# Sliding-window attention in a four-layer kernel: the second query tile's scores as two blocks of 64 queries with 128 keys each, and a new hand-written order

## The chip, the cores and the metric

The kernel runs on the eight cores of one Trainium2 chip, each with its own two of the 16 sequences and no exchange between cores. The time is the device time of the slowest core for one execution, in microseconds (us). Engines: PE is TensorE (matmuls; its weight loads are shown apart as PEld), DVE is VectorE, ACT is ScalarE, POOL is GpSimd, SP issues the DMAs.

## The reference, cut to what matters

Per sequence of 256 tokens and 256 channels, all in fp32:

```python
x = layernorm(x + selective_scan(x))            # 16 states per channel
x = layernorm(x + ternary_ffn(x))               # 1024 hidden, weights rounded to -1, 0, 1
x = layernorm(x + sliding_window_attention(x))  # 16 heads of 16, window 64
x = layernorm(x + gated_ffn(x))                 # 1024 hidden
...
# attention: query i sees the keys i-64 .. i
diff = C + qa[:, None] - ka[None, :]            # C = 64, chunks of 64 queries, 128 keys
mask = (diff >= 0) & (diff <= WINDOW) & (kv_pos >= 0)
attn = softmax(where(mask, q @ k.T * SCALE, -inf))
out = attn @ v
```

## The kernel before, in words

The two sequences (called 0 and 1) go through the stages P (input projections), S (scan), A (ternary feed-forward), B (attention) and C (gated feed-forward). Each engine has one queue of pieces, written out by hand in `ORDER_TEXT`: `0.B.score.2.1@4` in PE's list is sequence 0, stage B, score block 1 of unit 2, in PSUM bank 4. Each engine runs its list in order; semaphores hold a piece back until its inputs are there (`Signal.wait`), and `take` holds a PE piece back until the last holder of its bank is read (`freed`). ACT, DVE, POOL and SP have lists of their own. Nothing is planned at run time.

Stage B of one sequence, in the order of its data:
- `turn`: four PE transposes of the tokens (L1105), `x_hi` rounded by ACT (L756), `x_lo` as the rest on DVE (L910). Products with fp32 precision are made of such high and low parts in the type fp32r.
- `k`, `q`, `v`: 12 matmuls each (L1036). ACT writes the high part of k to partitions 0 to 63 of `k_parts` (L798), DVE the low part to 64 to 127 (L948). q is written twice by ACT (`q_hi`, L792) and its low part by DVE (`q_lo`, L957; its other half of partitions holds zeros, set by POOL at the start). DVE copies v to `Vz` (L967).
- `kx` (POOL or DVE, L538): `Kx` is `k_parts` four times, each time with all but one head's rows set to zero, so that one matmul with q gives the scores of four heads. 16 heads are 4 units.
- `score`, three blocks per unit: block 0 is the first 128 queries with 128 keys and four heads (512 columns); blocks 1 and 2 are the second 128 queries with 192 keys and two heads each (384 columns). Each block is three matmuls: q_lo, q_hi, and the mask added as an identity product in bf16 (L1172 to L1174). DVE takes the maximum (L976), ACT the exps with their sums (L813).
- `ptrans`, three groups of four 128x128 transposes per unit (L1185), copied to `PT0` and `PT1` by ACT (L823) or DVE (L983).
- `rd`: reciprocals of the sums, turned by PE (L1193). `pv`, one per two units: 16 matmuls of 32 output rows, four of them side by side in the array, 256 columns for the first key tile and 128 for the second (L1210; each fp32 matmul is recorded twice). Then `out_proj` and the norm.

While one sequence is in B, the other's A or C pieces stand between. Names in the rows below are those of the profile: `ps` any PSUM bank, `P` and `PT` the probabilities before and after transposition.

```python
nc.tensor.matmul(dst, q_lo[:, u, q0:q0 + P], k_, start=True, stop=False)
nc.tensor.matmul(dst, q_hi[:, u, q0:q0 + P], k_, start=False, stop=False)
nc.tensor.matmul(dst, ident_b[:], m_[:].unsqueeze(1).broadcast_to([P, n, wid]),
                 start=False, stop=True).then_inc(sc.sem, 1)
```

## Time and profile before

| | |
|---|---|
| Median of 3 runs | 186.37 us (185.87 to 186.62) |
| Profiled execution | 185.79 us |
| Span of its slowest core, from first to last instruction | 184.1 us (cores 181.0 to 184.1) |
| PE busy | 153.7 us, 83% of the span |
| DVE, ACT, POOL busy | 143.6, 124.9, 96.1 us |
| Mean granted TensorE clock on that core | 0.907 of 2.4 GHz |

The profile comes from one execution on its slowest core. Busy shares are means over stages that have different limits. A matmul's record is longer than its slot, because neighbouring ones overlap in the pipeline; the distance from one start to the next tells what it costs.

### The profile page before, as it was taken

How to read it: one execution, taken by the hardware profiler on the slowest of the kernel's cores; microseconds unless marked ns; L12 is line 12 of the kernel's file. 1: busy time of each engine (PE TensorE's matmuls, PEld its weight loads, DVE VectorE, ACT ScalarE, POOL GpSimd, SP SyncE). 2: the span in 40 equal slices, each digit the busy share in tenths (PEclk: the TensorE clock that was granted, in tenths of full speed). 3: DMA queues.
4: the chain of work that ended last, by engine and by line, in shares of the span. 5: the costliest groups of instructions: out<-in, count | busy, mean ns of one | idle time of the engine just before them, and what ended most of it. 6: DMA issues, size and time to landing. Idle time of an engine off the chain costs nothing.

```text
span 184.1 us, 3315 instructions; the slowest of 8 cores (181.0 to 184.1 us)
## 1 busy us (share of the span) xinstructions
PE 153.7 (83%) x1122; PEld 132.3 (72%) x1122; DVE 143.6 (78%) x276; ACT 124.9 (68%) x323; POOL 96.1 (52%) x73
## 2 busy tenths in 40 slices
PE   7775376856959598866999999999999999999990
PEld 2334255635949597756997888877869989999990
DVE  0159999997798899978689889897896727478973
ACT  2179689996978889405889989999996642553100
POOL 7302999999899698971078400218910092200031
PEclk9999957655587969997999999999999999999999
DMA  5379959799523279800000000000000000000011
GB/s 112 78 131 146 291 81 275 191 191 294 213 84 91 84 154 334 309 0 4 0 0 2 5 0 0 4 0 0 4 2 0 4 2 0 4 0 0 4 51 63
DMA packets 8672, 14.74 MB, mean 80 GB/s; under 512 B 784, under 2 KB 4560, under 8 KB 8656
## 3 DMA queue, kind: packets, MB, share of 16 engines
q1 hardware_dynamic: 8656, 14.54, 29.6%
q8 instruction: 9, 0.15, 0.3%
q14 instruction: 7, 0.06, 0.1%
HBM read 13.94 MB, written 0.59 MB: 79 GB/s over the span
## 4 chain that ended last, share of the span: by engine, by line
PE 57%; POOL 19%; issue 9%; DVE 8%; ACT 5%; POOLq 1%; DVEq 0%; ACTq 0%
PE ps L1036 27%; POOL hs L495 10%; PE ps L1138 8%; PE ps L1185 6%; PE ps L1210 3%; PE ps L1172 3%; POOL th L495 3%; PE ps L1174 3%; PE ps L1173 3%; PE ps L1013 2%; ACT ps L742 2%; PE ps L1105 1%; POOL hs L486 1%; POOL rstd L688 1%; DVE hs L486 1%
## 5 line engine op out<-in xcount | busy, mean ns | idle before, releaser
L742 ACT ACTIVATE ps<-delta,A_neg 128x255 f32<-128x255 f32 x64 | 27.1, 462 | 3.8 <-DVE hs L873 3.0
L873 DVE TENSOR_TENSOR_SCAN hs<-ps,hs 128x512 f32<-128x512 f32 x24 | 28.3, 1208 | 1.3 <-POOL hs L486 1.3
L1066 PE MATMUL ps<-ident,hs 128*128 128x128 f32 x96 | 19.1, 364 | 8.0 <-POOL hs L495 7.7
L813 ACT ACTIVATE P<-ps,nb 128x128 f32<-128x128 f32 (+1 forms) x64 | 24.5, 411 | 1.2 <-DVE nb L976 1.0
L688 POOL TENSOR_TENSOR rstd<-var_eps,half_neg 128x2 f32<-128x2 f32 (+1 forms) x10 | 6.4, 636 | 33.0 <-DVE var_eps L896 32.7
L1066 PEld LDWEIGHTS ps<-ident,hs 128*128 128x128 f32 x96 | 15.8, 191 | 10.7 <-POOL hs L495 10.3
L538 POOL TENSOR_TENSOR Kx<-k_parts,head 128x1024 fp32r<-128x1024 f32 x6 | 11.4, 1895 | 19.6 <-DVE k_parts L948 15.0
L924 DVE SCALAR_TENSOR_TENSOR th<-th,ps 128x256 f32<-128x256 f32 x32 | 12.9, 414 | 9.1 <-ACT gate L771 7.6
L495 POOL TENSOR_TENSOR hs<-hs,cs 128x1024 f32<-128x1024 f32 x7 | 16.5, 2363 | 0.5 <-DVE hs L873 0.3
L976 DVE TENSOR_REDUCE nb<-ps 128x2 f32<-128x384 f32 (+1 forms) x24 | 13.9, 595 | 2.3 <-PE ps L1174 2.3
L486 POOL TENSOR_TENSOR hs<-du,bs 128x1024 f32<-128x1024 f32 x4 | 9.5, 2372 | 11.0 <-DVE hs L486 11.0
L813 ACT ACTIVATION_READ_ACCUMULATOR P<-ps,nb 128x1 f32 x64 | 14.3, 224 | 0.0
L1138 PE MATMUL ps<-w_down,h_lo 128*128 128x256 f32 x48 | 12.8, 292 | 1.5 <-DVE hid L931 1.4
L769 ACT ACTIVATE th<-ps 128x256 f32<-128x256 f32 x16 | 6.1, 383 | 11.6 <-PE ps L1036 10.5
L1185 PE MATMUL ps<-ident,P 128*128 128x128 f32 x96 | 13.2, 275 | 0.5 <-ACT PT L823 0.3
L1138 PE MATMUL ps<-w_down,h_hi 128*128 128x256 f32 x48 | 12.3, 281 | 0.0
L1185 PEld LDWEIGHTS ps<-ident,P 128*128 128x128 f32 x96 | 10.9, 141 | 1.7 <-issue 1.3
L1036 PE MATMUL ps<-x_lo,w_up 128*128 128x256 f32 x32 | 9.9, 327 | 1.9 <-DVE hid L931 1.9
L1172 PE MATMUL ps<-Kx,q_lo 128*128 128x384 f32 (+1 forms) x24 | 10.8, 450 | 0.0
L1090 PE MATMUL ps<-ident,b_tok 128*128 128x128 f32 x40 | 7.8, 328 | 3.4 <-DVE hs L486 2.0
L1138 PEld LDWEIGHTS ps<-w_down,h_lo 128*128 128x128 f32 x48 | 9.0, 189 | 1.9 <-issue 1.6
L495 POOL TENSOR_TENSOR hs<-hs,gate 128x1024 f32<-128x1024 f32 x4 | 10.0, 2490 | 0.7 <-POOL hs L495 0.3
(176 smaller groups left out, 532.2 us busy)
## 6 DMA issues: line engine op xcount, KB each, us to landing
cs<-bc_rows SPq DMA_DIRECT2D x8, 256.0 KB, 6.1
gate<-bc_rows SPq DMA_DIRECT2D x8, 256.0 KB, 6.5
bs<-bc_rows SPq DMA_DIRECT2D x6, 256.0 KB, 6.4
w_raw<-wupT SPq DMA_DIRECT2D x1, 1024.0 KB, 12.0
w_raw<-wgateT SPq DMA_DIRECT2D x1, 1024.0 KB, 7.8
w_raw<-wdownT SPq DMA_DIRECT2D x1, 1024.0 KB, 12.1
w_gate<-wgT SPq DMA_DIRECT2D x1, 1024.0 KB, 10.4
w_up<-wuT SPq DMA_DIRECT2D x1, 1024.0 KB, 12.5
```

The lines of the kernel that those rows point to most:

```text
L486: eng.tensor_tensor(hs_slots[g % STATES], du[j][:].unsqueeze(1).broadcast_to([P, 2, DH, T]), rows.unsqueeze(2).broadcast_to([P, 2, DH, T]) ...
L495: eng.tensor_tensor(hs_slots[g % STATES], hs_slots[g % STATES], cs[g % SLOTS_C][:].unsqueeze(2).broadcast_to([P, 2, DH, T]), ALU.mult).the ...
L742: last = act.activation(dA[g % len(dA)][:, h, 1:], delta[j][:, h, 1:], ACT.Exp, scale=A_neg[:, h, i:i + 1])
L813: last = act.activation(dst, bank(j, "B", kind, u, b)[:, n * wid:(n + 1) * wid], ACT.Exp, bias=nb[:, u % 2, q, h:h + 1], accum_out=den[:, ...
L873: dve.tensor_tensor_scan(flat, dA[(j * NS + i) % len(dA)].rearrange("p h t -> p (h t)"), flat, 0.0, ALU.mult, ALU.add).then_inc(scn.sem, 1)
L924: dve.scalar_tensor_tensor(m, m, 1.0, pb[:, 0:T], ALU.add, ALU.mult).then_inc(mmd[f].sem, 1)
L976: dve.tensor_reduce(nb[:, u % 2, q, h0:h0 + n], bank(j, "B", kind, u, b)[:, :n * wid].rearrange("p (n w) -> p n w", n=n), AX.X, ALU.max, n ...
L1036: last = nc.tensor.matmul(dst, l, r, start=n == 0, stop=n == len(pairs) - 1)
L1066: last = nc.tensor.matmul(y[:, t * D + h * P:t * D + (h + 1) * P], hs_slots[(j * NP + n) % STATES][:, m, h, t * P:(t + 1) * P], ident[:], ...
L1138: last = nc.tensor.matmul(pb[:, 0:D], l, r, start=q == 0 and n == 0, stop=q == EK // 2 - 1 and n == len(terms) - 1)
L1172: nc.tensor.matmul(dst, q_lo[:, u, q0:q0 + P], k_, start=True, stop=False)
L1185: last = nc.tensor.transpose(pb[:, n * P:(n + 1) * P], x, ident[:])
```

## The change

The first 128 queries keep their block: 128 keys, four heads, 512 columns. The second 128 queries are now one block of 512 columns too: queries 128 to 191 see the keys 64 to 191, and queries 192 to 255 the keys 128 to 255, which is each time 128 keys. Both halves are made in one matmul: `q_second` holds the first 64 queries on partitions 0 to 63 and the other 64 on partitions 64 to 127, each with zeros where the other stands, and `k_parts` and `Kx` get a third dimension: key set 0 (the first 128 keys, high above low), set 1 (the high parts of the two shifted key ranges) and set 2 (their low parts). Per unit:

- scores: q_hi with set 0; then, in one piece, q_lo with set 0 on partitions 0 to 63, the band mask for block 1 on partitions 64 to 127 (`eye_twice`), the mask of block 0, and three products of `q_second`: seven matmuls of 512 columns for three of 512 and six of 384;
- two maxima and 8 exps of 128 columns for 4 of 128 and 4 of 192;
- two groups of four transposes and two copies for three and three. Either engine may copy;
- PV in three key tiles: 128 columns of the first, 64 with the keys 64 to 191 and 64 with the keys 128 to 255. `Vz` gets a third tile for the keys 64 to 191, which two DMAs put together from the other two (`vmid`, on SP behind v);
- k and q are written in more and smaller pieces: k 6 for 2 on ACT and on DVE, q 8 for 4 on ACT and 6 for 2 on DVE.

```diff
-        q_hi = sb("q_hi", [P, UNITS, T], F32R)
-        q_lo = sb("q_lo", [P, UNITS, T], F32R)
-        k_parts = sb("k_parts", [P, UNITS, T], F32R)
-        Kx = sb("Kx", [P, 2, HU, T], F32R)
-        Vz = sb("Vz", [P, TT, H, 2 * HC])
+        q_hi = sb("q_hi", [P, UNITS, P], F32R)
+        q_lo = sb("q_lo", [HALF, UNITS, P], F32R)
+        q_second = sb("q_second", [P, 2, UNITS, P], F32R)
+        k_parts = sb("k_parts", [P, UNITS, 3, P], F32R)
+        Kx = sb("Kx", [P, 2, HU, 3, P], F32R)
+        Vz = sb("Vz", [P, TT + 1, H, 2 * HC])
...
+                elif kind == "vmid":
+
+                    vz.wait(sp_, j, 2)
+                    sp_.dma_start(Vz[0:HALF, TT], Vz[HALF:P, 0]).then_inc(vmid.sem, 16)
+                    sp_.dma_start(Vz[HALF:P, TT], Vz[0:HALF, 1]).then_inc(vmid.sem, 16)
...
                 elif kind == "k":
                     km.wait(act, j, 1)
                     kx.wait(act, j - 1, UNITS)
-                    for half in range(2):
-                        last = act.activation(k_parts[0:64, half::2, :], bank(j, "B", kind)[64 * half:64 * half + 64, :]
-                                              .rearrange("p (g t) -> p g t", g=DH), ACT.Copy)
+                    for odd in range(2):
+                        src = bank(j, "B", kind)[64 * odd:64 * odd + 64, :].rearrange("p (g t) -> p g t", g=DH)
+                        act.activation(k_parts[0:HALF, odd::2, 0], src[:, :, 0:P], ACT.Copy)
+                        for c in range(2):
+                            last = act.activation(k_parts[c * HALF:(c + 1) * HALF, odd::2, 1],
+                                                  src[:, :, (c + 1) * HALF:(c + 1) * HALF + P], ACT.Copy)
                     last.then_inc(kh.sem, 1)
...
+                    keys = [Kx[:, u % 2, :, a] for a in range(3)]
+                    flat = pb[:].rearrange("p (n w) -> p n w", n=HU)
                     if b == 0:
-                        q0, k_, m_, n, wid = 0, Kx[:, u % 2, :, 0:P], mask0, HU, P
+                        nc.tensor.matmul(flat, q_hi[:, u], keys[0], start=True, stop=False)
                     else:
-                        q0, k_, m_, n, wid = P, Kx[:, u % 2, 2 * b - 2:2 * b, T - WIN:T], mask1, 2, WIN
-                    dst = pb[:, :n * wid].rearrange("p (n w) -> p n w", n=n)
-                    nc.tensor.matmul(dst, q_lo[:, u, q0:q0 + P], k_, start=True, stop=False)
-                    nc.tensor.matmul(dst, q_hi[:, u, q0:q0 + P], k_, start=False, stop=False)
-                    nc.tensor.matmul(dst, ident_b[:], m_[:].unsqueeze(1).broadcast_to([P, n, wid]),
-                                     start=False, stop=True).then_inc(sc.sem, 1)
+                        first = bank(j, "B", kind, u, 0)[:].rearrange("p (n w) -> p n w", n=HU)
+                        nc.tensor.matmul(first, q_lo[:, u], keys[0][0:HALF], start=False, stop=False)
+                        nc.tensor.matmul(flat, eye_twice[HALF:P], mask_band.unsqueeze(1).broadcast_to([HALF, HU, P]),
+                                         start=True, stop=False)
+                        nc.tensor.matmul(first, ident_b[:], mask_own.unsqueeze(1).broadcast_to([P, HU, P]),
+                                         start=False, stop=True).then_inc(sc.sem, 1)
+                        for n, (q, k_) in enumerate(((1, 1), (0, 2), (0, 1))):
+                            last = nc.tensor.matmul(flat, q_second[:, q, u], keys[k_], start=False, stop=n == 2)
+                        last.then_inc(sc.sem, 1)
...
+                    tiles = ((0, slice(0, P), PT0, slice(0, P)), (TT, slice(P, P + HALF), PT1, slice(0, HALF)),
+                             (1, slice(P + HALF, T), PT1, slice(HALF, P)))
                     for n in range(2):
-                        for t in range(TT):
+                        for i, (t, cols, probs, qs) in enumerate(tiles):
```

All four lists of `ORDER_TEXT` are written anew, the stages ahead of B too. In stage P, xproj of sequence 0 goes ahead of bcproj. On SP, the raw weights of w_up (`0.S.raw.0`) are issued behind three more row loads, one line of the list before and after:

```diff
-        0.P.rows 0.S.B.2 0.S.C.0 0.S.C.1 0.S.raw.0 0.S.C.2 0.S.C.3 0.S.B.5 0.S.C.4 1.P.rows 0.S.raw.1
+        0.P.rows 0.S.B.2 0.S.C.0 0.S.C.1 0.S.C.2 0.S.C.3 0.S.B.5 0.S.raw.0 0.S.C.4 1.P.rows 0.S.raw.1
```

POOL makes w_gate's low part ahead of sequence 0's Kx (it was on DVE) and one more product of the scan; DVE takes one more low part of the hidden units and three of sequence 1's for one, as well as sequence 1's first Kx, which was POOL's.

PE, the way from sequence 0's last score blocks to sequence 1's k product. Before (`L1105` is the turn, the rows with w_qkv are the k product, `L1185` transposes of probabilities):

```order
L1105 MATMUL ps<-ident,x_tok 128x128 x4
L1185 MATMUL ps<-ident,P 128x128 x4
L1172 MATMUL ps<-Kx,q_lo 128x384
L1173 MATMUL ps<-Kx,q_hi 128x384
L1174 MATMUL ps<-mask,ident_b 128x384
L1185 MATMUL ps<-ident,P 128x128 x4
L1036 MATMUL ps<-x_hi,w_qkv_lo 128x256
```

PE at the same place in the changed kernel (`L1202` are the transposes, `L1186` to `L1195` one unit's scores, `L1121` the turn):

```order
L1202 MATMUL ps<-ident,P 128x128 x4
L1186 MATMUL ps<-Kx,q_hi 128x512
L1202 MATMUL ps<-ident,P 128x128 x4
L1189 MATMUL ps<-Kx,q_lo 128x512
L1190 MATMUL ps<-mask,eye_twice 128x512
L1192 MATMUL ps<-mask,ident_b 128x512
L1195 MATMUL ps<-Kx,q_second 128x512 x3
L1202 MATMUL ps<-ident,P 128x128 x4
L1121 MATMUL ps<-ident,x_tok 128x128 x4
L1052 MATMUL ps<-x_hi,w_qkv_lo 128x256
```

The pieces that stood between the turn and the k product now stand ahead of the turn.

ACT, from sequence 1's turn (`x_hi`) to its first exps, before:

```order
L756 ACTIVATE x_hi<-ps 128x512
L823 ACTIVATE PT<-ps 128x512
L813 ACTIVATE P,den<-ps,nb 128x128 x4
L813 ACTIVATE P,den<-ps,nb 128x192 x2
L798 ACTIVATE k_parts<-ps 64x2x256 x2
L792 ACTIVATE q_hi<-ps 64x2x256 x4
L813 ACTIVATE P,den<-ps,nb 128x192 x2
L823 ACTIVATE PT<-ps 128x512 x3
L829 ACTIVATE rd_ch<-ps 128x256
L823 ACTIVATE PT<-ps 128x512
L813 ACTIVATE P,den<-ps,nb 128x128 x4
```

ACT at the same place in the changed kernel, from the k pieces on (`L819` and `L821` k, `L808` and `L811` q):

```order
L819 ACTIVATE k_parts<-ps 64x2x128
L821 ACTIVATE k_parts<-ps 64x2x128 x2
L819 ACTIVATE k_parts<-ps 64x2x128
L821 ACTIVATE k_parts<-ps 64x2x128 x2
L808 ACTIVATE q_hi<-ps 64x2x128 x2
L811 ACTIVATE q_second<-ps 64x2x64 x2
L808 ACTIVATE q_hi<-ps 64x2x128 x2
L811 ACTIVATE q_second<-ps 64x2x64 x2
L442 ACTIVATE PT<-ps 128x512
L834 ACTIVATE P,den<-ps,nb 128x128 x4
L842 ACTIVATE rd_ch<-ps 128x256
L442 ACTIVATE PT<-ps 128x512 x3
```

Two k and four q instructions have become six and eight; the copies and the last exps of sequence 0 stand behind them as before.

DVE, at the same handoff, before:

```order
L976 TENSOR_REDUCE nb<-ps 128x2
L948 TENSOR_TENSOR k_parts<-ps,k_parts 64x2x256 x2
L983 COPY PT<-ps 128x512
L957 SCALAR_TENSOR_TENSOR q_lo<-ps,q_hi 64x2x256 x2
L983 COPY PT<-ps 128x512
L987 RECIPROCAL rden<-den 128x16
L991 COPY rden_x<-rden 128x256
L976 TENSOR_REDUCE nb<-ps 128x4
```

DVE there in the changed kernel (`L535` is Kx of unit 0):

```order
L962 TENSOR_TENSOR k_parts<-ps,k_parts 64x2x128
L966 TENSOR_TENSOR k_parts<-ps,k_parts 64x2x128 x2
L962 TENSOR_TENSOR k_parts<-ps,k_parts 64x2x128
L966 TENSOR_TENSOR k_parts<-ps,k_parts 64x2x128 x2
L535 TENSOR_TENSOR Kx<-k_parts,head 128x1536
L974 SCALAR_TENSOR_TENSOR q_lo<-ps,q_hi 64x2x128
L978 SCALAR_TENSOR_TENSOR q_second<-ps,q_second 64x2x64 x2
L974 SCALAR_TENSOR_TENSOR q_lo<-ps,q_hi 64x2x128
L978 SCALAR_TENSOR_TENSOR q_second<-ps,q_second 64x2x64 x2
L1015 TENSOR_TENSOR o_ch<-ps,rd_ch 128x256
L1003 RECIPROCAL rden<-den 128x16
L1007 COPY rden_x<-rden 128x256
```

Kx of unit 0 has come to DVE, between k's pieces and q's, and the copies of PT are gone from between them.

## Rows read from the trace of the kernel before

**Rows 1.** The page's head and PE's busy time.

```profile
span 184.1 us, 3315 instructions; the slowest of 8 cores (181.0 to 184.1 us)
...
PE 153.7 (83%) x1122; PEld 132.3 (72%) x1122; DVE 143.6 (78%) x276; ACT 124.9 (68%) x323; POOL 96.1 (52%) x73
```

**Rows 2.** Stage table: stretch, length, busy us (instructions), clock, DMA share, GB/s.

```profile
80.00:92.00 12.00, 8.90 (x59) 8.46 (x60) 8.88 (x21) 6.17 (x9) 2.44 (x4) 0.86 0.01 1
...
104.00:116.00 12.00, 11.60 (x89) 10.19 (x88) 10.51 (x23) 10.85 (x48) 0.69 (x1) 1.00 0.00 1
116.00:128.00 12.00, 11.78 (x127) 8.81 (x126) 9.65 (x19) 11.10 (x40) 5.13 (x3) 1.00 0.01 1
...
140.00:152.00 12.00, 12.00 (x115) 11.08 (x114) 6.46 (x12) 6.61 (x17) 4.83 (x4) 1.00 0.01 2
```

**Rows 3.** PE's timeline: start, length, what, [idle before and releaser].

```profile
84.84 0.55 PE L1036 MATMUL ps<-x_hi,w_qkv_lo 128*128 128x256 f32 x1 [1.62 <-DVE x_lo L910]
...
111.80 0.60 PE L1105 MATMUL ps<-ident,x_tok 128*128 128x128 f32 x4
...
113.91 0.36 PE L1036 MATMUL ps<-x_hi,w_qkv_lo 128*128 128x256 f32 x1
...
121.29 0.48 PE L1172 MATMUL ps<-Kx,q_lo 128*128 128x512 f32 x1
...
140.88 0.36 PE L1036 MATMUL ps<-x_hi,w_gate_lo 128*128 128x256 f32 x1
```

**Rows 4.** The chain that ended last: a score matmul of 384 and of 512 columns.

```profile
102.17 0.18 PE ps L1173
...
103.70 0.24 PE ps L1173
```

**Rows 5.** PE's timeline around sequence 1's first PV.

```profile
136.07 0.34 PE L1174 MATMUL ps<-mask,ident_b 128*128 128x384 bf16 x1
136.33 1.51 PE L1210 MATMUL ps<-PT,Vz 128*32 128x256 f32 x32
137.77 1.09 PE L1185 MATMUL ps<-ident,P 128*128 128x128 f32 x8
138.70 0.60 PE L1105 MATMUL ps<-ident,x_tok 128*128 128x128 f32 x4
139.14 1.91 PE L1185 MATMUL ps<-ident,P 128*128 128x128 f32 x16
```

**Rows 6.** ACT's timeline: two exps, k and q, two neighbours of 256 columns.

```profile
113.41 0.37 ACT L813 ACTIVATE P<-ps,nb 128x128 f32<-128x128 f32 x1
...
113.75 0.38 ACT L813 ACTIVATE P<-ps,nb 128x128 f32<-128x128 f32 x1
...
115.62 1.20 ACT L798 ACTIVATE k_parts<-ps 64x512 fp32r<-64x512 f32 x2
117.05 2.40 ACT L792 ACTIVATE q_hi<-ps 64x512 fp32r<-64x512 f32 x4 [0.23 <-PE ps L1036]
...
143.07 0.38 ACT L769 ACTIVATE th<-ps 128x256 f32<-128x256 f32 x1
143.34 0.39 ACT L771 ACTIVATE gate<-ps 128x256 f32<-128x256 f32 x1
```

**Rows 7.** DVE's timeline: a piece of 256 columns, k, q and Kx.

```profile
94.32 0.42 DVE L931 TENSOR_TENSOR hid<-th,ps 128x256 f32<-128x256 f32 x1
...
116.94 1.39 DVE L948 TENSOR_TENSOR k_parts<-ps,k_parts 64x512 fp32r<-64x512 f32 x2
...
119.68 1.38 DVE L957 SCALAR_TENSOR_TENSOR q_lo<-ps,q_hi 64x512 fp32r<-64x512 f32 x2
...
123.42 1.22 DVE L538 TENSOR_TENSOR Kx<-k_parts,head 128x1024 fp32r<-128x1024 f32 x1
```

**Rows 8.** DMA issues (KB each, us to landing) and ACT's timeline at w_up's sum.

```profile
w_raw<-wupT SPq DMA_DIRECT2D x1, 1024.0 KB, 12.0
...
26.02 1.90 ACT L504 ACTIVATE w_up<-w_raw 128x2048 fp32r<-128x2048 f32 x1
```

338 lines of the change are left out of this document (169 added, 169 removed).

## The prediction

> **What bounds the kernel now.** I read the page's head and the stage table first. PE is the busiest engine (153.7 of 184.1 us), but the average hides two regimes [rows 1]. In the table, PE works 11.60, 11.78 and 12.00 of 12 us from 104 us on, at a granted clock of 1.00, while ACT works 10.85 and 11.10 of 12 in the two attention windows [rows 2]. So behind 85 us the end is set by PE's queue, with ACT only some 8% behind it; what is taken from PE comes off the time only as far as ACT, DVE and the handoffs between them let PE run ahead. Ahead of 85 us the scans and the POOL products set the pace, and PE waits.
>
> Then the timeline of PE, for four dates [rows 3]: sequence 0's k product starts at 84.84 (after a wait of 1.62 for x_lo), sequence 1's turn at 111.80 and its k product at 113.91, its first score at 121.29, and the first product of the last feed-forward stage at 140.88. From there on PE is full to the end. The change is confined to what lies between 84.84 and the last PV, so I forecast how these dates move.
>
> **PE work removed.** Pitches (start to start) count here, since the records overlap. A score matmul of 512 columns takes 0.235 (0.24 in the row), one of 384 takes 0.178 (0.18) [rows 4]. A unit (four heads) costs now 3 x 0.235 + 6 x 0.178 = 1.77 us; after, it has seven matmuls of 512, 7 x 0.235 = 1.65. Two of the seven (q_lo on partitions 0 to 63, the band mask on 64 to 127, in two banks) use half the rows of the array. The trace has no such matmul; the nearest is PV, which uses a quarter of its columns. Its slot runs from 136.07 + 0.18 = 136.25 to the first of the eight transposes, which must start 8 x 0.109 before 138.70, at 137.83: 1.58 us [rows 5]. (0.109 is 16 transposes in 139.14 to 140.88.) Its columns need 2 x (2 x 0.216 + 2 x 0.109) = 1.30, if 256 fp32 columns cost twice the 128 of a transpose; so going to the narrow shape and back costs 0.28. If the half-height pair runs together (-0.235) and pays such a change (+0.28), a unit costs 1.69. That is my value; the bounds are 1.41 (together, no change cost) and 1.93 (one after the other, and the cost), so the eight units save 0.6 us, between -1.3 and +2.9.
>
> The Trainium skill ("TensorEngine Tiling (Array Packing)", Key Properties) says that changing the tiling mode drains the engine while tiles of one mode work independently. The 0.28 us around PV agrees [rows 5]. By its page on TensorE (Part 3, what overlaps) the two halves of the pair would run as one, 0.24 for both, and a unit would be 1.41 plus the drains.
>
> Transposes: 12 per unit become 8, 32 fewer in all, x 0.109 = 3.5 us. PV: 128 + 64 + 64 columns for 256 + 128; if 64 columns cost half of 128, 2 x (2 x 0.109 + 4 x 0.055) + 0.28 = 1.16 us for 1.58, four times 0.42 = 1.7 us (nothing, if a short one costs what a 128-column one does). In sum 5.8 us of PE work.
>
> **Work added and removed elsewhere.** On ACT 32 exps shrink from 192 to 128 columns (these have a pitch of 0.34, their read included [rows 6]) and six of 16 PT copies go; that only eases it. But k and q are now written in pieces. On ACT k was 2 of 512 in 1.20, q 4 of 512 in 2.40 [rows 6]; now k is 6 of 256, q 4 of 256 and 4 of 128. Neighbouring 256-column instructions start 0.27 apart and take 0.38 [rows 6]; I take 0.33: k 2.0, q 2.3. On DVE k was 2 in 1.39, q 2 in 1.38; a 256-column piece takes 0.42 [rows 7], I take 0.38 and 0.25 for 128 columns: k 6 x 0.38 = 2.3, q 2 x 0.38 + 4 x 0.25 = 1.75. Kx grows by half, on DVE from 1.22 to 1.8 [rows 7].
>
> These small costs lie on the chain turn, k, Kx, first score, and the order takes the cover away: PE now has a transposition and a score block between the turn and the k product of sequence 1; after, the k product stands right behind the turn.
>
> **The dates after.** Sequence 0: up to the first score PE has the ffn blocks to do; k and q are 1.6 us longer on DVE, v is moved behind two gates, w_gate's low part leaves DVE for POOL. I find the first score within 0.3 us of today. Up to sequence 1's k product the date is set by the chain down, residual, norm, turn, x_hi, x_lo, of which nothing is shorter; PE's saved work turns into a wait there of about 2 us. I leave the date at 113.9.
>
> From k's start (0), sequence 1: ACT takes k at +1.7 (115.62 - 113.91), done +3.7; DVE k +6.0; Kx, now on DVE, +7.8; q_lo and q_second behind it on the same engine +9.5. The first score goes out at +9.5; it is +7.4 now. PE has 6.0 us of other work there (q, v, four groups of transposes, PV, rd), so it waits some 2 us more. Then to the last score block: 4 x 1.69 + rd 0.22 + PV 1.16 + four groups of transposes 1.75 + the output projection 1.7 = 11.6, at +21.1. ACT needs 32 exps x 0.344 = 11.0 from about +12 and keeps pace. Two groups of transposes, PV and the turn: 0.87 + 1.16 + 0.44, the turn begins at +23.1; from turn to product it is 2.1 us now (111.80 to 113.91) and the rest of the transposes hides under it. The first product of the last stage comes at +25.2, at 139.1 for 140.88: -1.8. Behind it one rd (0.22) has gone and one PV is shorter (0.42): -0.6. The norm, the stores and the tail behind the last matmul keep their work.
>
> **Ahead of 85 us** the order and the DMA queue are changed too. xproj goes ahead of bcproj, so the first scan can start about 1 us earlier; but w_raw for w_up, whose sum ACT takes at 26.02 [rows 8], is issued behind three more row loads and the sum stands earlier in ACT's queue, ahead of the dA that the eighth scan needs. It took 12.0 us to land [rows 8]. I expect the gain at the start to be eaten there, and take 0, with 1.5 us either way.
>
> **Sum:** -1.8 - 0.6 + 0 = -2.4 us: a span of 181.7 for 184.1, an execution of 183.4 for the profiled 185.79, and 184.0 against the median of 186.37, which lies 0.6 above the profiled one. A change of 0.5% (0.93 us) is about what can be told from none. Its own range is 182.4 to 185.4.
>
> **Rivals.**
> 1. All of PE's saving is kept (chance 0.12): 5.8 us from 186.37, 180.6. For it: PE is full from 104 us on. Against: ACT's 10.85 and 11.10 of 12, and the longer chain at sequence 1's k.
> 2. The half-height pair doesn't pack (0.15): a unit costs 1.93, 0.24 more than I took. The four units of sequence 1 lie on the path (+1.0), three of sequence 0 ahead of its down products too (+0.7): 185.7. For it: a PV costs 0.28 beyond its columns.
> 3. Slower, by the pieces (0.16): if a 256-column piece of k or q costs nearer to a 512 one (0.60 on ACT, 0.69 on DVE), each sequence has 18 on the chain to its first score. At 0.12 us more than I took each, that is 2.2 us per handoff, 4.3 for both, 1.9 net: 188.3. It decides from 0.09 a piece (3.3 us).
> 4. The clock falls in the new waits (0.10): in 80 to 92 us it was 0.86 of 2.4 GHz, after a stretch in which PE waited [rows 2, 3]. Another such stretch behind 112 us costs 0.14 x 12 = 1.7 us, which gives 185.7; two give 187.4.
> The forecast itself has 0.47.
>
> **How the numbers follow.** Faster by over 0.5%: nearly all of the forecast (0.44), rival 1 (0.12), a third of rival 2 (0.05), of rivals 3 and 4 some 0.05: 0.66. Slower: most of rival 3, part of 4, and a late w_raw: 0.18. The rest, 0.16, is no change. The range 181.3 to 187.5 takes in all but rival 1's better half and rival 3's worse one.
>
> **What would show it.** PE idle near 112 us and ahead of sequence 1's first score, some 4 us in sum; 64 transposes of P for 96; a score unit of 1.69 us from pitch; PV slots of 1.16; ACT's k at 2.0 and DVE's at 2.3 us; the last stage's first product near 139.1; PE full behind it. Wrong if the pieces cost the old 0.6 each, if POOL's products start later, or if the first score of sequence 0 slips.

## The result, and the profile after

| | before | after |
|---|---|---|
| Median | 186.17 us | 188.11 us |
| Ratio after/before | | 1.0079, 95% interval 1.0054 to 1.0104 |
| Profiled execution | 185.79 us | 188.38 us |
| Span of the slowest core (cores) | 184.1 (181.0 to 184.1) | 186.6 (182.2 to 186.6) |
| PE, DVE, ACT, POOL busy | 153.7, 143.6, 124.9, 96.1 | 147.9, 142.2, 123.8, 106.2 |

The change makes the kernel 0.8% slower; 184.0 was forecast, 1.3% faster. In some executions the cores of one die show a lower granted clock and the time is some per cent longer, whatever the kernel: they are in the medians, here and below, but not in the ratios. The page's head and busy times, to be set against [rows 1]:

```profile
span 186.6 us, 3367 instructions; the slowest of 8 cores (182.2 to 186.6 us)
...
PE 147.9 (79%) x1138; PEld 130.0 (70%) x1138; DVE 142.2 (76%) x278; ACT 123.8 (66%) x336; POOL 106.2 (57%) x76
```

PE is busy for 5.8 us less, as much as the forecast counted, and the span is longer: what PE saved it now waits. The stage table of the slowest core, in the order of [rows 2]:

```profile
80.00:92.00 12.00, 8.64 (x58) 7.96 (x57) 7.31 (x22) 3.42 (x5) 8.42 (x5) 0.86 0.00 1
...
104.00:116.00 12.00, 11.78 (x76) 9.11 (x75) 11.02 (x24) 10.26 (x48) 3.80 (x3) 1.00 0.01 2
116.00:128.00 12.00, 8.28 (x103) 7.42 (x103) 10.00 (x21) 10.87 (x37) 2.20 (x1) 1.00 0.00 1
140.00:152.00 12.00, 11.30 (x167) 10.37 (x166) 8.05 (x18) 8.08 (x29) 2.99 (x3) 1.00 0.01 2
```

Between 116 and 128 us PE works 8.28 us where it worked 11.78, at a full clock on this core. Its timeline has the dates that answer to [rows 3], with the longer waits. Around sequence 1's turn and first score they are 0.22, 1.41, 1.39 and 0.92, 3.9 us in sum, where the kernel before had 0.22:

```profile
87.62 0.36 PE L1052 MATMUL ps<-x_hi,w_qkv_lo 128*128 128x256 f32 x1 [1.61 <-DVE x_lo L923]
...
100.42 0.47 PE L1186 MATMUL ps<-Kx,q_hi 128*128 128x512 f32 x1
...
115.34 0.66 PE L1121 MATMUL ps<-ident,x_tok 128*128 128x128 f32 x4 [0.22 <-DVE x_tok L915]
117.41 0.39 PE L1052 MATMUL ps<-x_hi,w_qkv_lo 128*128 128x256 f32 x1 [1.41 <-DVE x_lo L923]
124.62 0.39 PE L1052 MATMUL ps<-w_qkv_lo,x_hi 128*128 128x256 f32 x1 [1.39 <-ACT PT L442]
127.67 0.46 PE L1186 MATMUL ps<-Kx,q_hi 128*128 128x512 f32 x1 [0.92 <-issue]
...
144.00 0.36 PE L1052 MATMUL ps<-x_hi,w_gate_lo 128*128 128x256 f32 x1 [0.21 <-DVE x_lo L923]
```

One core tells of one core; the execution ends with the slowest, and the cores scatter by 3 to 5 us. So these dates are taken from the timelines of all eight cores, in every run. The distances from the first k product on are remarkably constant. Two of them have a second, longer value (behind the slash, to within 0.4) on the cores whose granted clock had fallen there: sequence 0's first score, with 0.72 to 0.86 in 80 to 92 us on five cores of both kernels, and sequence 1's, with 0.63 to 0.80 in 116 to 120 us on three cores of the changed kernel. In us:

| stretch | before | after | moved | forecast |
|---|---|---|---|---|
| to sequence 0's k product, median (latest) core | 84.39 (85.92) | 85.44 (87.62) | +1.05 (+1.7) | 0 |
| from there to its first score | 10.56 / 12.1 | 11.58 / 13.2 | +1.0 | 0 |
| to sequence 1's k product | 16.96 | 16.98 | 0 | 0 |
| to sequence 1's first score | 7.38 | 10.26 / 10.7 | +2.9 | +2.1 |
| to the last stage's first product | 19.58 | 16.34 | -3.2 | -3.9 |
| to the end | 43.21 | 42.62 | -0.6 | -0.6 |

From sequence 0's k product to the end the other five rows give +0.1 for a forecast of -2.4, and the rest is lost ahead of it. There the first scan starts 1.9 us earlier (12.99 for 14.90, medians of the cores) and the eighth 1.2 us later (27.31 for 26.10). ACT's and DVE's timelines at that place, where [rows 8] had the sum without a wait:

```profile
25.32 1.91 ACT L501 ACTIVATE w_up<-w_raw 128x2048 fp32r<-128x2048 f32 x1 [3.90 <-DMA w_raw<-wupT]
27.14 0.19 ACT L501 ACTIVATION_READ_ACCUMULATOR w_up<-w_raw 128x1 f32 x1
27.23 1.65 ACT L758 ACTIVATE ps<-delta,A_neg 128x255 f32<-128x255 f32 x4
```

```profile
28.19 1.22 DVE L886 TENSOR_TENSOR_SCAN th<-ps,th 128x512 f32<-128x512 f32 x1 [2.26 <-ACT ps L758]
```

ACT waits 3.9 us for a load (3.4 in the median of the cores) ahead of its sum over w_up (L501, `sizes` in its list), and the decay factors (L758, `dA`) that the eighth scan needs stand behind it.

### The profile page after: what moved, and what is told of

It is laid out like the page before. It is cut to its first block, busy times and chain, and to the rows that moved or that the text cites. A ratio compares the mean times of both kernels' runs of the same rounds, so it can differ in the third digit from the quotient of the medians.

```text
span 186.6 us, 3367 instructions; the slowest of 8 cores (182.2 to 186.6 us)
## 1 busy us (share of the span) xinstructions
PE 147.9 (79%) x1138; PEld 130.0 (70%) x1138; DVE 142.2 (76%) x278; ACT 123.8 (66%) x336; POOL 106.2 (57%) x76
## 4 chain that ended last, share of the span: by engine, by line
PE 49%; DVE 16%; issue 11%; POOL 8%; DMA 8%; ACT 6%; SPq 1%; POOLq 0%; DVEq 0%
PE ps L1052 24%; PE ps L1154 9%; DMA w_raw<-wupT 7%; DVE hs L886 4%; PE ps L1082 3%; POOL hs L492 3%; POOL th L492 3%; PE ps L1121 2%; PE ps L1195 2%; PE ps L1029 2%; DVE stats L897 2%; DVE x_tok L915 2%; POOL rstd L704 1%; ACT k_parts L821 1%; PE ps L1106 1%
## 5 line engine op out<-in xcount | busy, mean ns | idle before, releaser
L758 ACT ACTIVATE ps<-delta,A_neg 128x255 f32<-128x255 f32 x64 | 26.9, 464 | 2.7 <-DVE hs L886 2.0
L886 DVE TENSOR_TENSOR_SCAN hs<-ps,hs 128x512 f32<-128x512 f32 x24 | 28.4, 1208 | 0.1
L535 POOL TENSOR_TENSOR Kx<-k_parts,head 128x1536 fp32r<-128x1536 f32 x6 | 16.5, 2747 | 16.1 <-DVE Kx L535 11.3
L834 ACT ACTIVATE P<-ps,nb 128x128 f32<-128x128 f32 x64 | 22.5, 399 | 2.1 <-PE ps L1202 1.5
L1082 PE MATMUL ps<-ident,hs 128*128 128x128 f32 x96 | 17.1, 343 | 3.2 <-POOL hs L492 3.2
L834 ACT ACTIVATION_READ_ACCUMULATOR P<-ps,nb 128x1 f32 x64 | 15.3, 238 | 0.0
L1154 PE MATMUL ps<-w_down,h_lo 128*128 128x256 f32 x48 | 13.5, 303 | 1.2 <-DVE h_lo L524 1.2
L704 POOL TENSOR_TENSOR rstd<-var_eps,half_neg 128x2 f32<-128x2 f32 (+1 forms) x10 | 6.4, 644 | 13.6 <-DVE var_eps L909 13.2
L1154 PE MATMUL ps<-w_down,h_hi 128*128 128x256 f32 x48 | 12.9, 291 | 0.0
L1106 PE MATMUL ps<-ident,b_tok 128*128 128x128 f32 x40 | 7.9, 332 | 5.9 <-DVE hs L483 5.0
L772 ACT ACTIVATE x_hi<-ps 128x512 fp32r<-128x512 f32 x6 | 3.6, 598 | 13.2 <-PE ps L1121 13.2
L886 DVE TENSOR_TENSOR_SCAN th<-ps,th 128x512 f32<-128x512 f32 x8 | 9.6, 1214 | 2.8 <-ACT ps L758 2.8
L996 DVE TENSOR_REDUCE nb<-ps 128x4 f32<-128x512 f32 x16 | 10.9, 684 | 0.6 <-PE ps L1192 0.4
L1106 PEld LDWEIGHTS ps<-ident,b_tok 128*128 128x128 f32 x40 | 5.7, 168 | 7.0 <-issue 6.9
## 6 DMA issues: line engine op xcount, KB each, us to landing
w_raw<-wupT SPq DMA_DIRECT2D x1, 1024.0 KB, 13.2
```

The lines of the kernel that those rows point to most:

```text
L535: eng.tensor_tensor(Kx[:, u % 2].rearrange("p h a k -> p h (a k)"), k_parts[:, u].rearrange("p a k -> p (a k)").bitcast(F32).unsqueeze(1) ...
L758: last = act.activation(dA[g % len(dA)][:, h, 1:], delta[j][:, h, 1:], ACT.Exp, scale=A_neg[:, h, i:i + 1])
L834: last = act.activation((P0, P1)[b][:, u % 2, h], bank(j, "B", kind, u, b)[:, h * P:(h + 1) * P], ACT.Exp, bias=nb[:, u % 2, b, h:h + 1], ...
L886: dve.tensor_tensor_scan(flat, dA[(j * NS + i) % len(dA)].rearrange("p h t -> p (h t)"), flat, 0.0, ALU.mult, ALU.add).then_inc(scn.sem, 1)
L996: dve.tensor_reduce(nb[:, u % 2, b], bank(j, "B", kind, u, b)[:].rearrange("p (n w) -> p n w", n=HU), AX.X, ALU.max, negate=True).then_inc ...
L1082: last = nc.tensor.matmul(y[:, t * D + h * P:t * D + (h + 1) * P], hs_slots[(j * NP + n) % STATES][:, m, h, t * P:(t + 1) * P], ident[:], ...
```

## The experiments

All times are medians; the ratio is to the kernel before on the same chip, with its 95% interval.

### Which half of the order costs: the front or the attention

Two complementary kernels. In the first, all five lists (ACT, DVE, PE, POOL and SP; it is five that were written anew) up to sequence 0's attention are those of before, the rest is as changed; in the second the reverse. In the list of SP:

```diff
-        0.P.rows 0.S.B.2 0.S.C.0 0.S.C.1 0.S.C.2 0.S.C.3 0.S.B.5 0.S.raw.0 0.S.C.4 1.P.rows 0.S.raw.1
+        0.P.rows 0.S.B.2 0.S.C.0 0.S.C.1 0.S.raw.0 0.S.C.2 0.S.C.3 0.S.B.5 0.S.C.4 1.P.rows 0.S.raw.1
```

> The changed kernel with the order of all five lists up to sequence 0's attention taken from the kernel before (the stages P, S and A of sequence 0, and the loads), and the attention and everything behind it as changed. Theory: the changed order at the front costs, because w_raw for w_up lands later and the ternary weights and a low part stand later in the queues; sequence 0's k product then comes back from 85.44 (median of the cores) to 84.4 us, and the time falls by about 1 us, from 188.1 to 187.1 or a little below. Rival: the later date of the k product is scatter between executions, or comes from the new constants that POOL sets at the start; then the date stays at 85.4 and the time at 188.1. What lies between the k product of sequence 0 and the end should in both cases be 98.3 us, as in the changed kernel.

> The complement: the kernel before, with the changed kernel's order up to sequence 0's attention and its loads. Theory: k product of sequence 0 at 85.4 instead of 84.4, and the time 187.2 for 186.2. Rival (scatter or constants): 84.4 and 186.2. If POOL's earlier start (1.6 us) were worth something, it would be below 186.2.

Measured: 185.64 us (0.9988, 0.9961 to 1.0015) and 188.22 us (1.0112, 1.0078 to 1.0146). Sequence 0's k product starts at 83.5 us (latest core 84.9) and at 84.9 (86.9). The front's order costs 0.9 to 1.1%, 1.7 to 2.1 us, twice what the median of the cores says: its later dates scatter more, and the slowest core counts. A single execution is a weak witness here: with the same front the median core's date was 84.4 in the kernel before and 83.5 in this one. Over four executions of each front (before, e1, e7, e8; after, e2, e3, e4) it averages 83.7 and 84.8, the latest core's 84.9 and 86.8. The attention change with all behind it is worth 0.12 to 0.33%, which neither interval tells from nothing.

### The wait for the load

Two cures, each one move in the changed kernel: the load of w_raw ahead of three row loads again (as in the SP diff above, alone), or ACT's sum behind three more dA, in ACT's list:

```diff
-0.S.dA.6 1.P.ln 0.S.sizes.0 0.S.dA.7 0.S.dA.8 1.P.relu 0.S.dA.9 0.S.dA.10
+0.S.dA.6 1.P.ln 0.S.dA.7 0.S.dA.8 1.P.relu 0.S.dA.9 0.S.sizes.0 0.S.dA.10
```

> The changed kernel with one load moved: w_raw for w_up is issued ahead of the three row loads again. Theory: in the changed kernel ScalarE waits 3.4 us (median of the cores) for w_raw ahead of the sum, and the dA of the eighth scan stands behind that sum, so that the scan starts at 27.3 us although the first one started 1.9 us earlier than before the change. Issued 2.3 us earlier, w_raw lands by 22 to 23 us: the wait falls to under 1.3 us, the eighth scan starts at 24.3 to 25.3, sequence 0's k product at 83.5 to 84.5 instead of 85.4, and the time is 185.8 to 186.8. Rival: the front loses its time further back, where GpSimd waits for the ternary weights' low parts; then the eighth scan comes early but k stays at 85.4 and the time at 188.1. If all of the earlier start is kept, 184.6.

> The changed kernel with one instruction moved instead: ScalarE's sum over w_up goes behind the dA of the tenth scan, as before the change; the load stays late. Theory: the same wait is now behind the dA that the scans need next, so the eighth scan starts at 24.3, one with a later number waits about 1 us less than the 3.1 us lost now; k product at 83.7 to 84.7, time 186.0 to 187.0. Rival as for the load: k at 85.4, time 188.1.

Measured: 185.65 us (0.9963, 0.9924 to 1.0002) and 184.63 us (0.9928, 0.9896 to 0.9960). With the sum moved, ACT's timeline shows no wait at it:

```profile
24.63 1.90 ACT L501 ACTIVATE w_up<-w_raw 128x2048 fp32r<-128x2048 f32 x1
26.43 0.19 ACT L501 ACTIVATION_READ_ACCUMULATOR w_up<-w_raw 128x1 f32 x1
26.52 4.20 ACT L758 ACTIVATE ps<-delta,A_neg 128x255 f32<-128x255 f32 x10
```

The eighth scan starts at 24.0 us (expected 24.3), sequence 0's k product at 82.5 (latest core 83.5), 2.9 us earlier than in the changed kernel. The load lands as late as ever (median of the cores 24.2 us, 24.4 in the changed kernel); moving one sum behind three dA takes 1.5% off, about 2.8 us, more than expected. With the load moved instead, the median of the cores is even 0.6 us better at the k product (81.96), but one core is at 85.9, and it decides. In both the rival, k at 85.4 and 188.1 us, is refuted: the time was lost at this wait.

### The handoffs: where the later first scores come from

In the changed kernel, ACT's k of sequence 0 stands behind the turned tokens of sequence 1. One swap on ACT (`1.A.turn.0 0.B.k` to `0.B.k 1.A.turn.0`):

> The changed kernel with one move: on ScalarE sequence 0's k goes ahead of the rounding of sequence 1's turned tokens, as it stood before the change. Theory: k waits there for a turn of which it needs nothing; ScalarE starts it about 2 us earlier, VectorE's k follows at once, and the first score of sequence 0 comes 1.0 us nearer to its k product (11.6 or 13.1 us behind it become 10.6 or 12.1). If that is kept, 187.1; if the chain through sequence 1's down products, which has 0.5 us more on it, decides sequence 1's k product, it is lost again and the time stays at 188.1. Rival: the 18 pieces of k and q make the first score late; then it moves by less than 0.3 us.

Measured: 187.76 us (1.0094, 1.0058 to 1.0131), as slow as the changed kernel, and the first score came 12.46 us behind the k product instead of 11.58, later, not earlier. Both the theory and its rival fell: sequence 1's hidden blocks, which stand ahead of the score on PE, now waited for x_lo (1.67 us on PE's timeline).

The second handoff, seen on ACT and DVE of the changed kernel (against [rows 6, 7]):

```profile
119.14 0.38 ACT L819 ACTIVATE k_parts<-ps 64x256 fp32r<-64x256 f32 x1 [0.63 <-PE ps L1052]
119.42 0.76 ACT L821 ACTIVATE k_parts<-ps 64x256 fp32r<-64x256 f32 x2
120.20 0.38 ACT L819 ACTIVATE k_parts<-ps 64x256 fp32r<-64x256 f32 x1
120.48 0.76 ACT L821 ACTIVATE k_parts<-ps 64x256 fp32r<-64x256 f32 x2
```

```profile
121.27 0.42 DVE L962 TENSOR_TENSOR k_parts<-ps,k_parts 64x256 fp32r<-64x256 f32 x1 [1.10 <-ACT k_parts L821]
121.71 0.85 DVE L966 TENSOR_TENSOR k_parts<-ps,k_parts 64x256 fp32r<-64x256 f32 x2
122.57 0.43 DVE L962 TENSOR_TENSOR k_parts<-ps,k_parts 64x256 fp32r<-64x256 f32 x1
123.01 0.87 DVE L966 TENSOR_TENSOR k_parts<-ps,k_parts 64x256 fp32r<-64x256 f32 x2
123.91 1.76 DVE L535 TENSOR_TENSOR Kx<-k_parts,head 128x1536 fp32r<-128x1536 f32 x1
125.70 0.42 DVE L974 SCALAR_TENSOR_TENSOR q_lo<-ps,q_hi 64x256 fp32r<-64x256 f32 x1
```

A row of six pieces on ACT, then one on DVE, then Kx and q: nothing overlaps. Two ways to make them overlap. One hands k over in two halves (`k_high` counts 2 per sequence), on the kernel with the old front:

```diff
-                    last.then_inc(kh.sem, 1)
+                        last.then_inc(kh.sem, 1)
...
-                    kh.wait(dve, j, 1)
                     for odd in range(2):
+                        kh.wait(dve, j, odd + 1)
```

> The changed attention with the front of before (185.64 us when run), and VectorE starts k's low parts when ScalarE has the first three of its six pieces, not all six. Theory: the many small pieces, one engine after the other, are what the first score of each sequence waits for; VectorE starts 1.05 us earlier in both handoffs, sequence 1's first score comes 9.2 us behind its k product for 10.25, sequence 0's 1.05 nearer too. If both are kept the time is 183.6, if only sequence 1's is (sequence 0's first score hides behind other work of PE), 184.6. Rival: ScalarE's and PE's own work is the limit behind the handoff (ScalarE's exps, v's bank), and the first product of the last stage does not move; the time stays at 185.6. Kept out of the sum: both engines now read the same bank at a time.

Measured: 185.13 us (0.9948, 0.9921 to 0.9974), 0.4% below the same kernel without it, with intervals that just overlap. Sequence 1's first score comes 9.20 us behind its k product on five cores, as expected, but 10.37 on three whose granted clock had fallen (0.69 to 0.94 in 116 to 120 us). The last stage's first product follows 25.8 us behind the k product on the five (26.6 without the change) and 27.1 on the three. Sequence 0's first score did not move (11.60), which is the next question but one.

The other gives sequence 1's first Kx to POOL (2.75 us, beside DVE's q) and its second to DVE:

> The changed kernel with sequence 1's first Kx made by GpSimd (as before the change) and its second by VectorE behind q. Theory: VectorE does k's low part, Kx and q in a row, 2.6 + 1.8 + 1.9 us, and the first score waits for the sum; with GpSimd's 2.75 us beside q's 1.9 the first score comes 0.9 to 1.0 us earlier (10.25 us behind the k product becomes 9.3), and as PE is full behind it the time falls by as much, to 187.2. Rival: PE is behind by v's bank and its copies on ScalarE, and ScalarE's 32 exps are the limit up to the last stage; then the first score moves, but the first product of the last stage does not, and the time stays at 188.1.

Measured: 189.61 us (1.0229, 1.0185 to 1.0274), worse than either prediction of it. On three cores the first score came at 9.34, as the theory had it, and the last stage 30.4 us behind the k product; on five at 10.4 and 27.2. On one of the three, all engines' timelines:

```profile
124.12 1.76 DVE L535 TENSOR_TENSOR Kx<-k_parts,head 128x1536 fp32r<-128x1536 f32 x1 [0.95 <-issue]
...
126.27 2.75 POOL L535 TENSOR_TENSOR Kx<-k_parts,head 128x1536 fp32r<-128x1536 f32 x1 [2.24 <-PE ps L1195]
...
126.53 2.63 DVE L1007 COPY rden_x<-rden 128x256 f32<-128x256 f32 x1
...
129.22 0.44 PE L1210 MATMUL ps<-ident,rden_x 128*128 128x128 f32 x2 [2.27 <-DVE rden_x L1007]
129.59 1.94 PE L1228 MATMUL ps<-PT,Vz 128*32 128x128 f32 x48
```

The copy of 256 columns, 0.29 us where no POOL product runs, lasts from 126.53 until 129.16, just past the end of POOL's product (129.02). PE waits 2.3 us for it, and the PV behind it takes 1.94 us for 1.09: the clock has fallen (0.86 in 128 to 140 us on this core). DVE's own Kx, above, had stood 0.95 us until POOL's first Kx was over (124.04). The test, on the kernel with both cures: the copy ahead of Kx.

```diff
-1.S.high2.2 1.B.k 1.B.kx.0 1.B.q 0.B.pv.0 0.B.rden.1 1.B.score.0.0
+1.S.high2.2 1.B.k 1.B.q 0.B.rden.1 1.B.kx.1 0.B.pv.0 1.B.score.0.0
```

> As e9_both, with sequence 1's first Kx on GpSimd and its second on VectorE, as in e4_kx_pool, but with the broadcast copy of the reciprocals put ahead of VectorE's Kx. In e4_kx_pool that copy took 2.65 us instead of 0.29 on the three cores where it began under GpSimd's third Kx, PE then waited 2.3 us, the clock fell, and the last stage came 30.4 us behind the k product instead of 27.2. Theory: VectorE's copy and GpSimd's product hold each other off; moved away from the third Kx it takes at most 0.9 us, no core shows 30.4, and the first score, at 8.3 behind k, is worth up to 0.9 us: 183.2 to 184.1. Rival: the copy was slow for another reason, and PE's wait comes back on some cores; the time is 186 or more, as in e4_kx_pool.

Measured: 184.66 us (0.9909, 0.9877 to 0.9941). The copy takes 0.29 us on every core and no core shows 30.4; the first score comes at 9.1 at best, where 8.3 was expected, and the stretch behind it takes 17.0 instead of 16.6, so that this order gives nothing over the one without it. That the copy is held by the product is shown, the gain of 0.9 us isn't there. The same hold stands in the changed kernel, on every core and at a smaller price: the copy of 0.48 us begins 0.33 us ahead of the end of POOL's product (125.80 + 2.75 = 128.55).

```profile
125.80 2.75 POOL L535 TENSOR_TENSOR Kx<-k_parts,head 128x1536 fp32r<-128x1536 f32 x1 [11.29 <-DVE Kx L535]
...
128.22 0.48 DVE L1007 COPY rden_x<-rden 128x256 f32<-128x256 f32 x1
```

The Trainium skill ("SBUF — State Buffer", two separate sides) says that VectorE and GpSimd share a pair of ports by an exclusive lock, held for a whole instruction, and that VectorE needs it in its two-port modes or, against a GpSimd instruction that reads SBUF, with two inputs in SBUF. The trace agrees in the copies of 2.63 and 0.48 us and in the Kx that began 0.08 us behind POOL's.

### Does the half-height pair run together

q_lo (partitions 0 to 63) and the band mask (64 to 127) parted by the full-height mask of block 0, on the kernel with the old front:

```diff
                         nc.tensor.matmul(first, q_lo[:, u], keys[0][0:HALF], start=False, stop=False)
-                        nc.tensor.matmul(flat, eye_twice[HALF:P], mask_band.unsqueeze(1).broadcast_to([HALF, HU, P]),
-                                         start=True, stop=False)
                         nc.tensor.matmul(first, ident_b[:], mask_own.unsqueeze(1).broadcast_to([P, HU, P]),
                                          start=False, stop=True).then_inc(sc.sem, 1)
+                        nc.tensor.matmul(flat, eye_twice[HALF:P], mask_band.unsqueeze(1).broadcast_to([HALF, HU, P]),
+                                         start=True, stop=False)
```

> The changed attention with the front of before (185.64 us when run), and the two matmuls of half height apart: the full-height mask of block 0 now stands between q_lo (partitions 0 to 63) and the band mask (64 to 127). Theory: the pair runs together for 0.235 us and pays about 0.26 for the change of shape to half height and back, which gives the 1.67 us of a unit; apart they cost two slots and two such changes, 2.17 us a unit, 4.0 us of PE work for eight units; four of them and three of sequence 0 lie on the path, so the time rises by 1.5 to 3.5 us, to 187.1 to 189.1. Rival: the pair never ran together, and a change of shape costs nothing; then a unit has 7 x 0.235 = 1.65 us in either order and the time stays at 185.6.

Measured: 188.96 us (1.0157, 1.0124 to 1.0190), 3.3 above the same kernel with the pair together. One unit from its q_hi to the transposes behind it, together (the changed kernel) and apart:

```profile
132.68 0.48 PE L1186 MATMUL ps<-Kx,q_hi 128*128 128x512 f32 x1
133.09 0.49 PE L1189 MATMUL ps<-Kx,q_lo 64*128 64x512 f32 x1
133.09 0.39 PE L1190 MATMUL ps<-mask,eye_twice 64*128 64x512 bf16 x1
133.51 0.39 PE L1192 MATMUL ps<-mask,ident_b 128*128 128x512 bf16 x1
133.55 1.04 PE L1195 MATMUL ps<-Kx,q_second 128*128 128x512 f32 x3
134.43 0.60 PE L1202 MATMUL ps<-ident,P 128*128 128x128 f32 x4
```

```profile
131.48 0.48 PE L1186 MATMUL ps<-Kx,q_hi 128*128 128x512 f32 x1
131.89 0.50 PE L1189 MATMUL ps<-Kx,q_lo 64*128 64x512 f32 x1
132.32 0.39 PE L1190 MATMUL ps<-mask,ident_b 128*128 128x512 bf16 x1
132.64 0.39 PE L1192 MATMUL ps<-mask,eye_twice 64*128 64x512 bf16 x1
132.96 0.97 PE L1195 MATMUL ps<-Kx,q_second 128*128 128x512 f32 x3
133.76 0.60 PE L1202 MATMUL ps<-ident,P 128*128 128x128 f32 x4
```

1.75 us together, 2.28 apart: +0.53, expected 0.50. The pair starts at one moment and shares a slot, and a step from full to half height or back has a pitch of 0.41 and 0.42 us where 0.235 is usual: 0.17 to 0.18 for each change of height. A unit is 7 x 0.235 - 0.235 + 2 x 0.17 = 1.75. Apart, seven slots and four changes make 2.28 with 0.16 a change. Had the pair never shared a slot, the two orders would ask for 0.05 and 0.16 a change, which don't fit together. Three units ahead of sequence 1's k product move that stretch by 1.5 us. The four behind its first score move theirs by 1.6, not 2.1: the turn, which waited 0.5 us for x_tok in the changed kernel, doesn't wait here.

### Both cures, and the first score of sequence 0

First the sum is moved and k handed over in two halves, in the changed kernel; then two moves are tried on top of it: v ahead on PE (`0.B.q 0.B.v 1.A.ffn.0.0`), and ACT's rd.1 behind sequence 1's first two score pieces:

> The changed kernel with the two cures together: ScalarE's sum over w_up behind the dA of the tenth scan, and VectorE's k started at ScalarE's third piece. Theory: the two lie in different stretches and add up: k product of sequence 0 at 82.5 (as with the sum moved alone), sequence 1's first score 9.2 us behind its k product, its first last-stage product 25.8 behind it for 26.6; time 184.63 - 0.5 = 184.1, faster than both kernels. Rival: with the earlier front the cores' scatter in sequence 0 decides the slowest core, and nothing is added: 184.6.

> As e9_both, with one more move: on PE sequence 0's v stands ahead of sequence 1's first two hidden blocks, as before the change. Open is why sequence 0's first score comes 1.0 us later behind its k product than before (11.6 for 10.6 on the cores whose clock doesn't fall). Theory: PE comes to the third hidden block before VectorE's six pieces have let go of k's bank; with v ahead the blocks start 1.6 us later and don't meet it: 11.2, and the time 0.3 us below e9_both. Rival: VectorE's queue (12 pieces of k and q ahead of the gates) holds back the later blocks, whichever bank it is; then 11.6 and no change, or worse, as v's copy stands behind two gates.

> As e9_both, with ScalarE's copy of the turned reciprocals (rd.1 of sequence 0) behind the exps of sequence 1's first unit. In the changed kernel ScalarE sits idle 2.4 us for it while the maxima of the first block are there. Theory: ScalarE's exps, 11 us in 16.3, set the pace from the first score to the last stage; started 1 us earlier they bring the last stage's first product 0.3 to 0.6 us nearer: 183.6 for 184.1. Rival: PV's output waits for this copy and holds VectorE's queue, which makes the next maxima late; then it gets slower by up to 1 us.

Measured: 184.41 us (0.9906, 0.9870 to 0.9942); 184.97 (0.9898, 0.9852 to 0.9944); 184.89 (0.9922, 0.9898 to 0.9946). The second cure can't be told beside the first (0.2%), nor can the two moves. v ahead leaves the first score at 11.60, to 0.01 us. rd.1 behind makes the stretch behind the first score 17.2 for 16.6, as its rival had it: DVE waits at PV's output, ahead of the next maxima.

```profile
128.17 0.42 DVE L1015 TENSOR_TENSOR o_ch<-ps,rd_ch 128x256 f32<-128x256 f32 x1 [2.55 <-ACT rd_ch L842]
```

A date that doesn't move when its supposed cause is moved hangs on something else. PE's blocks waited for k's and q's PSUM banks, held until DVE has done the pieces. On PE's timeline this is a wait ahead of a hidden block, for k's in the changed kernel and for q's with both cures:

```profile
91.84 0.39 PE L1052 MATMUL ps<-x_lo,w_up 128*128 128x256 f32 x1 [0.30 <-DVE k_parts L966]
```

```profile
92.79 0.39 PE L1052 MATMUL ps<-x_lo,w_up 128*128 128x256 f32 x1 [0.38 <-DVE q_second L978]
```

So these blocks went to other banks (`1.A.ffn.0.2@4` to `@1`, `0.4@2` to `@4`, `0.6@1` to `@2`); and, apart, the PT copy of unit 2 ahead of sequence 1's q on ACT, since v's product waits for its bank; and all together:

> As e9_both, with other PSUM banks for sequence 1's hidden blocks 2, 4 and 6 (1, 4 and 2 for 4, 2 and 1; the two halves of the down product change banks with them). Bank 1 lies idle there, while block 2 waits for k's bank and block 4 for q's, which VectorE lets go at 9.3 us behind the k product, two blocks (2.1 us) ahead of the first score. Theory: k and q in small pieces, 2.1 and 2.7 us on ScalarE for 1.2 and 2.4, hold q's bank longer, and that alone puts the first score at 11.6; with the banks exchanged it comes at 10.6 to 10.9 on the cores whose clock doesn't fall, and the time falls by up to 0.8 us, from 184.4 to 183.6. Rival: the blocks wait for ScalarE's and VectorE's work on the blocks before them, not for the banks; then 11.6 and no change.

> As e9_both, with ScalarE's copy of the turned probabilities 2.0 ahead of sequence 1's q. PE's v product waits 1.1 us for the bank that this copy empties. Theory: the wait goes, the first score of sequence 1 comes 9.2 us behind the k product on all cores instead of 9.2 on three and 10.4 on five, and the time falls by 0.3 to 1.0 us. Rival: the upper level is the clock's alone, fallen in the wait for x_lo ahead of the k product; then both levels stay, and the time too.

> The cures of e9_both, e13_banks and e14_pt_early together. Theory: they add up, 184.4 - 0.8 - 0.5 = 183.1. Rival: the slowest core is set by the scatter of the front and the clock, and nothing under 184.0 is seen.

Measured: 184.71 us (0.9881, 0.9828 to 0.9935), 186.47 (1.0004, 0.9982 to 1.0027), 186.75 (1.0018, 0.9992 to 1.0043). The PT copy can't go ahead: its place in PT is free only when PV 0 has read it, and PV 0 stands behind q on PE. ACT then waits in front of q, and sequence 1's first score comes at 11.8 on six of eight cores, for 9.2 to 10.4:

```profile
117.09 0.60 ACT L442 ACTIVATE PT<-ps 128x512 f32<-128x512 f32 x1 [1.88 <-PE ps L1228]
```

The other banks alone (184.71 us) took PE's waits for k's and q's away, and sequence 0's first score still came at 11.60, now with a wait of its own and with a name on it:

```profile
92.57 0.47 PE L1186 MATMUL ps<-Kx,q_hi 128*128 128x512 f32 x1 [0.66 <-DVE Vz L988]
```

`0.B.score.0.0@0` takes the bank of `0.B.v@0`, and DVE copies v behind k, q and two gates. So v to bank 1, the score to q's bank, and the blocks around them dealt anew:

```diff
-        1.A.ffn.0.1@7 0.B.v@0 1.A.ffn.0.2@4 1.A.ffn.0.3@5 1.A.ffn.0.4@2 1.A.ffn.0.5@3 0.B.score.0.0@0
+        1.A.ffn.0.1@7 0.B.v@1 1.A.ffn.0.2@0 1.A.ffn.0.3@5 1.A.ffn.0.4@3 1.A.ffn.0.5@4 0.B.score.0.0@2
```

> As e9_both, with the PSUM banks of v, the hidden blocks and the first score dealt anew, so that no block waits for k's or q's bank and the first score takes q's bank, not v's. Theory: what puts the first score at 11.6 us behind the k product is that VectorE comes late to k, q and v, one behind the other, while their banks are wanted; with none wanted it comes at 10.8 to 10.9 on the cores whose clock doesn't fall, and the down products and sequence 1's k product move with it: 0.7 us, time 183.7 for 184.4. Rival: the order of VectorE's and GpSimd's work on Kx and the maxima puts it at 11.6 in any case, or the clock's scatter between cores hides it: no change of the time.

Measured: 184.01 us (0.9870, 0.9826 to 0.9913), the lowest of all kernels here, though its interval overlaps that of the same kernel with the old banks (0.9906). The first score comes at 10.79 on the cores with a full clock: three banks in a row held it, each hiding the next. But the way to sequence 1's k product is 17.6 us instead of 17.0 now, as a later unit's score waits for POOL's Kx, and 28.4 us between the two k products is hardly less than 28.6:

```profile
100.06 0.50 PE L1186 MATMUL ps<-Kx,q_hi 128*128 128x512 f32 x1 [0.56 <-POOL Kx L535]
```

### The attention change on its own

The attention of before behind the changed and cured front, twice:

> The kernel before with the changed kernel's front and the sum over w_up put back behind the dA of the tenth scan: the old attention behind the cured front, to be set against e6_sizes_late (184.63), which has the new attention. Theory: attention and everything behind it are worth -0.5 us as with the old front, so this runs at 185.1, and the cured front alone is worth -1.3 us. Rival: the new attention is worth nothing or costs, by the later first scores; then 184.6 or less.

> The same kernel as e16_old_att (the attention of before behind the cured front), to be set against e6_sizes_late with 184.63. Theory: the new attention is worth 0.5 us, so 185.1 (the one undisturbed run of e16 gave 185.61). Rival: it is worth nothing: 184.6.

Measured: 185.43 us (0.9940, 0.9905 to 0.9975) in the second; the first gave one comparable time, 185.61, and no ratio. So the new front without its wait is worth 0.6%, 1.1 us, and the new attention behind it (0.9928) 0.12%, 0.2 us, inside the intervals. It also shows the wait once more: the same one move of the sum takes the old attention from 1.0112 to 0.9940, 1.7%, as it took the new one from 1.0079 to 0.9928.

## Why the prediction was wrong

Two steps failed, and each cost about 2 us of the 3.9 between the forecast (-2.4) and the result (+1.5).

The first is "Ahead of 85 us ... I expect the gain at the start to be eaten there, and take 0". The place was named and nearly the mechanism: w_raw issued behind three more row loads, the sum earlier in ACT's queue, ahead of the dA that the eighth scan needs. But the earlier start and the later load were set against each other as if they cancelled, without working out either. On the slowest core of before the load was issued at 9.84, landed 12.0 us later [rows 8] at 21.8, and ACT came to the sum at 26.02: 4.2 us to spare. Issued 2.3 us later it would land at about 24; with the sum three scans (3.4 us) earlier in the queue and the first scan 1.9 us earlier, ACT would be there at about 21. That is a wait of some 3 us on the scans' path, against 1.9 won. On the slowest core of the changed kernel the load took 13.2 us and landed at 25.30, and ACT was there at 21.42: 3.5 us later and 4.6 us earlier than before make of 4.2 to spare a wait of 3.9. Measured in the median of the cores: a wait of 3.4 us and +1.05 at the k product; in the time +1.7 to 2.1 us, beyond the 1.5 allowed. Cured, the step is worth -1.1 us.

The second is the handoffs in "The dates after", the -1.8 of the sum with its -0.6: forecast -2.4 from the first k product on, measured +0.1 in the dates and -0.2 to -0.6 us in the time. Sequence 0's first score, taken as unmoved, came 1.0 later; sequence 1's came 0.8 later than forecast; the last stage's first product another 0.7. With the first step cured the whole change comes to 184.63 us, 0.7% faster where 1.3% was forecast, and most of that comes from the front, for which nothing was forecast.

Point by point behind 85 us:
- **First score of sequence 0 "within 0.3"**: +1.0. "v is moved behind two gates" was in the text and priced at nothing; in the new order the score takes v's bank. Shown by e13 and e17, which gets 0.8 of it back; k's and q's banks hide behind it. The pieces of k and q took 1.7 us longer on DVE, where the text says 1.6 and its own prices give 1.3. The slip is one of the signs that the prediction named as its own refutation.
- **Sequence 1's k product left in its place**: right relative to the first score (16.98 for 16.96); PE's saved work turned into waits there, of 1.4 us for x_lo and 0.2 for x_tok. With those ahead of the first score they make 3.9 us, for the "some 4" that were to show it.
- **First score of sequence 1 at +9.5**: 10.26, on three cores 10.7. ACT's k was right (done at +3.8, forecast +3.7), as was Kx (1.76). DVE's k took 2.6 for 2.3: its pieces have a pitch of 0.435, not 0.38. q took 1.86 for 1.75, with a further 0.1 in the step from Kx to the score. The rest is 0.1 each for ACT's k and for the start of the score. So rival 3 (the pieces) has 0.055 a piece for k on DVE and some 0.02 for the others, 0.5 us over 18 pieces; the 0.09 a piece from which it was to decide are not reached.
- **11.6 to the last score block**: 11.5. A unit costs 1.75 us for 1.69, and the pair packs, so rival 2 falls; the change of shape, taken as 0.28 from PV's slot, is 2 x 0.17. PV's slot was 1.02 us for 1.16. Here two small errors cancel.
- **Turn 2.0 behind the last block, first product 2.1 behind the turn**: 2.6 and 2.2. The turn waited 0.5 us for sequence 0's norm, which had been behind PE's queue before. Hence -3.2 for -3.9.
- **-0.6 behind it**: right.
- **Rival 1** (all of PE's saving kept) is refuted: 5.8 us of PE work went, and from the first k product on 0.1 us was lost.
- **Rival 4** (the clock falls in the new waits) is there, but smaller: on the slowest core the granted clock stayed at 1.00, on three others it fell to 0.63 to 0.80 in 116 to 120 us, and their first score came 0.4 to 0.5 us later. With k in two halves those cores stand at 10.4 for 9.2, which takes back what the halves won there.

What stays open: why, with the load moved back (e5), one core's k product came 4 us behind the best ones, while its tenth scan was among the first. The scatter of the cores ahead of 85 us was seen in every run and not explained. One part of it has a name: with the new front, on some cores (four of eight in the changed kernel, none with the old front), DVE waits 1.1 us for PE's spreading of the rows of B (L1106) ahead of the seventh scan. On these four the granted clock was 0.75 to 0.88 in 12 to 26 us, on the others 0.98 to 0.99; what the wait costs at the k product is not shown.

## What to carry to other kernels

When an order changes, price each load and each wait by its two dates, that of the data and that of the engine's arrival, and never let an earlier arrival stand against a later load as a gain and a loss: they add up to one wait. List for each stretch which PSUM bank the first instruction behind it takes, and who empties that bank; moving an "unimportant" copy behind other work moves that instruction. And work taken from the busiest engine is worth only what the handoffs at both ends of the stretch let through: here 5.8 us of PE work bought 0.2 to 0.6.

## What the runs showed of the hardware

- Two fp32r/bf16 matmuls of 512 columns on the two halves of the partitions, into two banks, run in one slot of 0.24 us; each change between full and half height costs 0.16 to 0.18 us (1.75 us a unit together, 2.28 apart).
- A copy on DVE from SBUF to SBUF that begins under a POOL product of 2.75 us ends just behind it: 2.63 us for 0.29, on three of eight cores in one order, on none in another, and 0.48 on all cores of the changed kernel, where only the product's last 0.33 us lay over it.
- Work in small pieces of 64 partitions by 256 columns: a pitch of 0.28 to 0.39 us on ACT, of 0.43 on DVE.
